# Folding a layer normalisation into the weight behind it, moving the group masks to VectorE, a searched order of work, and filler matmuls

### What does this kernel compute?

```python
x = x + L0_attn(_layernorm(x), ...)     # causal attention, 16 heads, ALiBi
x = x + L0_ffn(_layernorm(x), ...)      # top-1 routing to 8 experts
x = x + L1_attn(_layernorm(x), Wq, Wk)
x = x + L1_ffn(_layernorm(x), weight, disha)

def _layernorm(x, axis=-1, eps=1e-05):
    m = jnp.mean(x, axis=axis, keepdims=True)
    v = jnp.var(x, axis=axis, keepdims=True)
    return (x - m) / jnp.sqrt(v + eps)

def L1_attn(x, Wq, Wk):                 # axis 0 is the batch of 4, axis 1 the 1024 positions;
    q = jnp.einsum('sbd,ed->sbe', x, Wq)   # attention runs over the 4 rows of one position
    k = jnp.einsum('sbd,ed->sbe', x, Wk)
    scores = jnp.einsum('sbd,tbd->bst', q, k) / x.shape[2] ** 0.5
    align = jax.nn.softmax(jnp.tanh(scores), axis=2)
    return jnp.einsum('bst,tbd->sbd', align, x)

def L1_ffn(x, weight, disha):
    result = jnp.einsum('bsd,od->bso', x, weight)
    pooled = x.reshape(*x.shape[:-1], 2, 64).sum(axis=-2)
    return result + pooled @ disha
```

### What was edited?

The last normalisation is no longer applied to the rows. The weight is multiplied by `centre`, the identity less 1/128, on TensorE (`wfc`), which takes the mean out; the product runs on the rows themselves, and `add_out` multiplies its output by the row's reciprocal root. `a1` goes away, and `t4` depends on `mix` alone; `m1`, `p1` and `n1` run beside it and meet it in `add`. The mask moves from GpSimd to VectorE. `list_schedule` tries 1,500 disturbed priorities and keeps the order with the earliest modelled end; the table of durations is new, with a lag of 1500 ns for a gather's landing. TensorE runs 18 filler matmuls behind the experts and 6 more when the first chunk has landed.

```diff
-    return list_schedule(items, 150, 150)
+    return list_schedule(items, 180, 150, 1500)
 ...
+    for trial in range(trials):
+        key = {i: rank[i] + (6000 * rng.standard_normal() if trial else 0.0) for i in items}
 ...
+            i = max((w for w in ways if starts[w] <= first + soon), key=key.get)
 ...
+        if best is None or end < best:
+            best, best_order = end, order
 ...
-              ("te", "act", 1260, ("mixed", DEEP)), ("mask", "pool", 1300, None), ("mixed", "pe", 1100, ("mix", 1)),
-              ("mix", "dve", 3000, None), ("p1", "pool", 1050, None), ("n1", "dve", 750, None), ("a1", "act", 1700, ("t4", DEEP)), ("t4", "pe", 900, ("x4", 1)),
-              ("x4", "act", 620, ("f", DEEP)), ("f", "pe", 1100, ("add", 1)), ("add", "dve", 700, None)]
+              ("mask", "dve", 690, ["te"], None), ("mixed", "pe", 1750, ["mask"], ("mix", 1)), ("mix", "dve", 1400, ["mixed"], None),
+              ("m1", "dve", 1500, ["mix"], None), ("p1", "pool", 1050, ["m1"], None), ("n1", "dve", 520, ["p1"], None),
+              ("t4", "pe", 900, ["mix"], ("x4", 1)), ("x4", "act", 600, ["t4"], ("f", DEEP)), ("f", "pe", 1200, ["x4"], ("add", 1)),
+              ("add", "dve", 1400, ["f", "n1"], None)]
 ...
-            nc.gpsimd.tensor_tensor(ee[:, j % DEEP], ee[:, j % DEEP], samet[:, :].unsqueeze(1).to_broadcast([P, CH, P]),
-                                    ALU.mult).then_inc(em_ready, 1)
 ...
+        def mask(j):
+            dve.wait_ge(ee_ready, j + 1)
+            nc.vector.tensor_tensor(ee[:, j % DEEP], ee[:, j % DEEP], samet[:, :].unsqueeze(1).to_broadcast([P, CH, P]),
+                                    ALU.mult).then_inc(em_ready, 1)
 ...
             last.then_inc(x3_ready, 1)
-            dve.wait_ge(x3_ready, j + 1)
-            moments(1, j)
 ...
-            nc.vector.tensor_tensor(res[:, j % 2, :, :], x2[:, CH * j:CH * j + CH, :],
-                                    psOut.rearrange("p (i d) -> p i d", i=CH), ALU.add).then_inc(res_ready, 1)
+            for i in range(CH):
+                u = CH * j + i
+                last = nc.vector.scalar_tensor_tensor(res[:, j % 2, i, :], psOut[:, P * i:P * i + P], nt[:, 1, 0, u:u + 1],
+                                                      x2[:, u, :], ALU.mult, ALU.add)
+            last.then_inc(res_ready, 1)
 ...
+        nc.tensor.matmul(psBack[:, P:2 * P], centre[:, :], wft[:, :], start=True, stop=True).then_inc(back_psum, 1)
 ...
+        idle_work(psS, 18)
+        pe.wait_ge(y_in[0], 16 * CH)
+        idle_work(psS, 6)
 ...
         def t4(j):
-            pe.wait_ge(xn4_ready, j + 1)
+            pe.wait_ge(x3_ready, j + 1)
 ...
-                last = nc.tensor.transpose(psT4[:, P * i:P * i + P], xn4[:, j % DEEP, i, :], ident[:, :])
+                last = nc.tensor.transpose(psT4[:, P * i:P * i + P], x2[:, CH * j + i, :], ident[:, :])
 ...
-                last = nc.tensor.matmul(psOut[:, P * i:P * i + P], xt4[:, j % DEEP, P * i:P * i + P], wft[:, :], start=True, stop=True)
+                last = nc.tensor.matmul(psOut[:, P * i:P * i + P], xt4[:, j % DEEP, P * i:P * i + P], wfc[:, :], start=True, stop=True)
 ...
-            elif name == "a1":
-                apply_of(1, j)
```

More of the change, by code:

```diff
@@ L1057, in build, with list_schedule @@
             scattered=scattered), r, out)
-def list_schedule(items, hop, soon):
+def list_schedule(items, hop, soon, trials=1):
     for i, (_, _, _, after) in items.items():
         after += [(i[0], i[1] - 1)] if (i[0], i[1] - 1) in items else []
+        after[:] = sorted(set(after))
     followers = {i: [] for i in items}
@@ L1074, in height @@
         return rank[i]
[L1076 to L1088, removed]
+    for i in items:
+        height(i)
+    rng = np.random.default_rng(1)
+    best, best_order = None, None
+    for trial in range(trials):
+        key = {i: rank[i] + (6000 * rng.standard_normal() if trial else 0.0) for i in items}
+        free = dict(dve=0.0, act=0.0, pe=0.0, pool=0.0, lag=0.0)
+        missing = {i: len(items[i][3]) for i in items}
+        ready = {i: items[i][2] for i in items}
+        ways = [i for i in items if not missing[i]]
+        order, end = [], 0.0
+        while ways:
+            starts = {i: max(ready[i], free[items[i][0]]) for i in ways}
+            first = min(starts.values())
+            i = max((w for w in ways if starts[w] <= first + soon), key=key.get)
+            engine, time = items[i][:2]
+            done = starts[i] + time
+            if engine != "lag":
+                free[engine] = done
+            end = max(end, done)
+            order.append(i)
+            ways.remove(i)
+            for f in followers[i]:
+                missing[f] -= 1
+                ready[f] = max(ready[f], done + (hop if items[f][0] != engine else 0))
+                if not missing[f]:
+                    ways.append(f)
+        if best is None or end < best:
+            best, best_order = end, order
+    return best_order
 GROUPS = [(QC * b, QC * b + 1) for b in range(EARLY)] + [(k,) for k in range(QC * EARLY, CHUNKS)]
@@ L1201, in last_plan @@
     XE, DEEP = 4, 2
-    STAGES = [("g", "pool", 5200, None), ("m0", "dve", 1450, None), ("p0", "pool", 1050, None), ("n0", "dve", 750, None), ("a0", "act", 1700, ("mixed", XE)), ("t3", "pe", 900, ("x3", 1)),
-              ("x3", "act", 620, ("s", DEEP)), ("u", "pe", 1100, ("ut", 1)), ("ut", "act", 620, ("s", DEEP)), ("s", "pe", 1100, ("te", 1)),
-              ("te", "act", 1260, ("mixed", DEEP)), ("mask", "pool", 1300, None), ("mixed", "pe", 1100, ("mix", 1)),
-              ("mix", "dve", 3000, None), ("p1", "pool", 1050, None), ("n1", "dve", 750, None), ("a1", "act", 1700, ("t4", DEEP)), ("t4", "pe", 900, ("x4", 1)),
-              ("x4", "act", 620, ("f", DEEP)), ("f", "pe", 1100, ("add", 1)), ("add", "dve", 700, None)]
+    STAGES = [("g", "pool", 5200, [], None), ("landed", "lag", 1500, ["g"], None), ("m0", "dve", 1450, ["landed"], None),
+              ("p0", "pool", 1050, ["m0"], None), ("n0", "dve", 700, ["p0"], None), ("a0", "act", 1650, ["n0"], ("mixed", XE)),
+              ("t3", "pe", 900, ["a0"], ("x3", 1)), ("x3", "act", 600, ["t3"], ("s", DEEP)), ("u", "pe", 900, ["x3"], ("ut", 1)),
+              ("ut", "act", 600, ["u"], ("s", DEEP)), ("s", "pe", 1200, ["ut"], ("te", 1)), ("te", "act", 1260, ["s"], ("mixed", DEEP)),
+              ("mask", "dve", 690, ["te"], None), ("mixed", "pe", 1750, ["mask"], ("mix", 1)), ("mix", "dve", 1400, ["mixed"], None),
+              ("m1", "dve", 1500, ["mix"], None), ("p1", "pool", 1050, ["m1"], None), ("n1", "dve", 520, ["p1"], None),
+              ("t4", "pe", 900, ["mix"], ("x4", 1)), ("x4", "act", 600, ["t4"], ("f", DEEP)), ("f", "pe", 1200, ["x4"], ("add", 1)),
+              ("add", "dve", 1400, ["f", "n1"], None)]
     items = {}
     for j in range(CHUNKS):
-        for at, (name, engine, time, held) in enumerate(STAGES):
-            items[name, j] = (engine, time, 0, [(STAGES[at - 1][0], j)] * (at > 0))
+        for name, engine, time, after, held in STAGES:
+            items[name, j] = (engine, time, 0, [(a, j) for a in after])
             if held and j >= held[1]:
                 items[name, j][3].append((held[0], j - held[1]))
-    return list_schedule(items, 150, 150)
+    return list_schedule(items, 180, 150, 1500)
 LAST_ORDER = last_plan()
@@ L1228, in later_stages @@
     aqk = sb("aqk", [P, D])
-    wft = sb("wft", [P, D])
+    wft, centre, wfc = sb("wft", [P, D]), sb("centre", [P, P]), sb("wfc", [P, D])
     at = sb("at", [P, 2, CW])
@@ L1249, in later_stages @@
     inv = sb("inv", [P, TILES])
-    xn4, xt4 = sb("xn4", [P, DEEP, CH, D]), sb("xt4", [P, DEEP, CW])
+    xt4 = sb("xt4", [P, DEEP, CW])
     res = sb("res", [P, 2, CH, D])
@@ L1266, in later_stages @@
     fold_psum, fold_ready = sem("fold_psum"), sem("fold_ready")
-    ve_ready, nt_ready = ([sem(f"{n}{i}") for i in range(2)] for n in ("ve_ready", "nt_ready"))
+    ve_ready, nt_ready = [sem(f"ve_ready{i}") for i in range(2)], sem("nt_ready")
     root_ready = [sem(f"root_ready{i}") for i in range(2)]
@@ L1270, in later_stages @@
     s_psum, th_ready, ee_ready, em_ready, mix_psum, x3_ready = (sem(n) for n in ("s_psum", "th_ready", "ee_ready", "em_ready", "mix_psum", "x3_ready"))
-    xn4_ready, t4_psum, xt4_ready, f_psum, res_ready = (sem(n) for n in ("xn4_ready", "t4_psum", "xt4_ready", "f_psum", "res_ready"))
+    t4_psum, xt4_ready, f_psum, res_ready, wfc_ready = (sem(n) for n in ("t4_psum", "xt4_ready", "f_psum", "res_ready", "wfc_ready"))
     res_out = [sem(f"res_out{i}") for i in range(2)]
@@ L1348, in root @@
             nc.gpsimd.tensor_tensor(rs[:, z, c], ve[:, z, c], half_pow[:, 0:CH], ALU.pow).then_inc(root_ready[z], 1)
-        def mask(j):
-            pool.wait_ge(ee_ready, j + 1)
-            nc.gpsimd.tensor_tensor(ee[:, j % DEEP], ee[:, j % DEEP], samet[:, :].unsqueeze(1).to_broadcast([P, CH, P]),
-                                    ALU.mult).then_inc(em_ready, 1)
```

(42 more changed lines are left out.)

### Where does the old version spend its time?

The page is one execution under the profiler, slowest core; times in us unless marked ns, Lnnn a source line. Parts: engine busy times, 40 slices in busy tenths (PEclk is TensorE's granted clock), DMA queues, the critical chain, the costliest instruction groups (busy, mean ns, idle before and its releaser), DMA issues. The chain is left out here.

```text
span 698.6 us, 13620 instructions
## 1 busy us (share of the span) xinstructions
PE 528.6 (76%) x4834; PEld 246.1 (35%) x4834; DVE 494.8 (71%) x993; ACT 440.2 (63%) x802; POOL 246.1 (35%) x339
## 2 busy tenths in 40 slices
PE   3674889899999889899889889887565439036775
PEld 2441233332333223333333332321364327024564
DVE  4999778799888888799878879860184406227773
ACT  1970378678878778778777877878252405035774
POOL 2562012222222225322345221234146640588730
PEclk9996599999999999999999999999865559656878
DMA  7389435476325233204132203100322445100013
GB/s 177 97 172 283 100 103 133 125 188 196 98 35 117 57 69 81 57 6 85 38 58 52 55 6 86 43 8 4 87 68 87 129 144 221 61 24 16 8 30 92
DMA packets 66755, 61.11 MB, mean 87 GB/s; under 512 B 12113, under 2 KB 56050, under 8 KB 66676
## 3 DMA queue, kind: packets, MB, share of 16 engines
q1 hardware_dynamic: 58000, 53.97, 30.7%
q10 hardware_dynamic: 6128, 2.90, 1.6%
q0 software_dynamic: 2560, 3.38, 1.6%
HBM read 33.03 MB, written 29.85 MB: 90 GB/s over the span
## 5 line engine op out<-in xcount | busy, mean ns | idle before, releaser
L898 DVE TENSOR_REDUCE neg_max<-bank 128x2 f32<-128x1024 f32 (+2 forms) x320 | 342.0, 1114 | 60.4 <-PE bank L811 56.4
L929 ACT ACTIVATE probs<-ring 128x512 f32<-128x512 f32 (+4 forms) x485 | 302.1, 677 | 72.5 <-PE ring L839 60.0
L839 PE MATMUL ring<-q_operand,k_operand 56*128 56x512 bf16 (+3 forms) x768 | 163.0, 331 | 19.5 <-ACT probs L929 14.9
L860 PE MATMUL sums<-probs,v_all 128*9 128x512 f32 (+3 forms) x1536 | 161.3, 492 | 5.4 <-POOL probs L966 4.0
L966 POOL TENSOR_SCALAR_AFFINE_SELECT probs<-probs 128x512 f32<-128x512 f32 x128 | 80.9, 638 | 211.3 <-ACT probs L929 210.8
L811 PE MATMUL bank<-k_operand,q_operand 54*128 54x512 bf16 (+3 forms) x768 | 142.7, 340 | 7.0 <-DVE v_all L596 5.3
L839 PEld LDWEIGHTS ring<-q_operand,k_operand 56*128 56x128 bf16 x768 | 50.3, 94 | 148.2 <-ACT probs L929 103.3
L805 PE MATMUL bank<-masks 64*128 64x128 bf16 (+2 forms) x768 | 71.4, 225 | 7.0 <-DVE neg_max L898 5.8
L811 PEld LDWEIGHTS bank<-k_operand,q_operand 54*128 54x128 bf16 x768 | 45.8, 97 | 23.6 <-DVE neg_max L898 12.0
L805 PEld LDWEIGHTS bank<-masks 64*128 64x128 bf16 x768 | 36.1, 96 | 41.4 <-DVE neg_max L898 28.8
L1340 POOL DMA_INDIRECT early<-expert_out,back x32 | 32.6, 1018 | 38.7 <-issue 38.7
(11 more groups left out here) (173 smaller groups left out, 660.5 us busy)
## 6 DMA issues: line engine op xcount, KB each, us to landing
q_operand<-q_rows SPq DMA_DIRECT2D x64, 96.0 KB, 3.8
k_operand<-k_rows SPq DMA_DIRECT2D x32, 192.0 KB, 4.5
q_rows<-early SPq DMA_DIRECT2D x36, 128.0 KB, 2.4
k_rows<-early SPq DMA_DIRECT2D x36, 128.0 KB, 2.4
expert_rows<-fill SPq DMA_DIRECT2D x16, 257.0 KB, 4.3
rows<-expert_rows SPq DMA_DIRECT2D x8, 514.0 KB, 6.4
weighted_sums<-osum SPq DMA_DIRECT2D x128, 18.0 KB
sums_in<-in_L_attn_x SPq DMA_DIRECT2D x4, 512.0 KB, 7.5
```

The source lines that it names most:

```text
L839: last = nc.tensor.matmul(psS[:, bank, w * j:w * j + w], k_op[rows, buf, p, P * kb:P * kb + P], q_op[rows, buf, c, p, q0:q0 + w], start=Tr ...
L860: last = nc.tensor.matmul(psO[32 * i:32 * i + HD + 1, q0:q0 + w], v_all[:, n, kb, i, :], probs[:, u % NPROBS, i // 2, i % 2, 0:w], start=u ...
L898: nc.vector.tensor_reduce(neg_max[:, n % 2, slot, kc, :, pairs[0]:pairs[-1] + 1, t % CH], src, AX.X, ALU.max, negate=True).then_inc(a_read, 1)
L929: nc.scalar.activation(dst, src, ACT.Exp).then_inc(ring_read, 1)
```

### What were the times without the change?

| | before |
|---|---|
| median of the timed runs | 701.05 us |
| the profiled execution's own time | 700.41 us |
| its span | 698.6 us |
| busy PE / DVE / ACT / POOL | 528.6 / 494.8 / 440.2 / 246.1 us |
| instructions PE / DVE / ACT / POOL | 4834 / 993 / 802 / 339 |
| PE clock granted, mean over the span | 0.884 of full speed |
| DVE `stats<-early` 128x6 f32<-128x128 f32, x64 | 13.9 us busy, 281 ns mean |
| ACT `xe<-early,nt` 128x128 f32, x32 | 13.0 us busy, 481 ns mean |

### Did it help?

The edit saved 1.1% of the run time.

The changed kernel takes 692.69 us (median of 5 runs, 690.87 to 697.35) against 700.6 us (5 runs, 697.47 to 701.3). The ratio is 0.9892, with a 95% interval of 0.9857 to 0.9928: 7.6 us faster, between 5.0 and 10.0. Ratios and times leave out executions in a slower state of the chip, of which there is one: 704.98 us, in the last experiment.

A forecast was written before the change was run, and what follows sets the result against it. It took the last stage as bound by the gather's rate at first, then by chain length with PE and DVE sharing the backlog. Savings of 6.8 + 2 + 2 and 2.5 gave 13 us: 688 us, range 681 to 694.

The forecast's parts named there:

- the four terms of the sum: Last stage: 6.8 us at the tail, 2 from earlier gathers, 2 from filler matmuls, 2.5 from a shorter backlog.
- Step 1: Last chunk, from mix to closing addition: second normalisation leaves the path, net 6.8 us less at the tail.
- between them lie: Last chunk's 10.4 us from mix to closing addition, told as second moments, root, scales and application, which leave the path.
- Step 2: GpSimd in the last stage: without three masks ahead, the last gather issues some 3.5 us earlier, counted as 2.
- Step 3: TensorE before the first chunk: fillers lift the clock, about 4 us less in its chain, half hidden, so 2.
- of the 4 that were counted on: First chunk's chain: about 4 us less through fillers lifting the clock, of which the gather's rate hides half.
- Step 4: Backlog of the last stage: it becomes shorter, 2.5 us less.
- VectorE near even: VectorE, per chunk: mask costs about 0.7 us and larger addition 0.7, offset by mask stalls that go away.
- the 64 us that were expected behind 613 us: VectorE after 613 us: some 64 us of work, fuller than before, which could run late.
- entered in the sum only as a risk: Searched order from wrong durations makes engines wait and VectorE run late, eating all gain: 704 us; chance of slower 0.04.

The follow-up runs named there:

- the last experiment: The changed kernel with the first three roots on GpSimd each put one gather of four blocks later: 696.5 us (median of six), ratio 0.9935.

### Why the kernel became faster by less than was summed, and partly for other reasons

The prediction said 688 us, 13 less than before; measured are 692.69, 7.6 less by the ratio. The direction and the range held, but of the four terms of the sum one came near its size for a wrong reason, one was too small and two gave nothing that shows in the time. That the time fell into the range is in part luck: the order of the steps, which alone is worth 4.5 us, was in no term.

**The main cause.** The gain comes from the shortened work and the new order together. All of the shortened work (the second normalisation folded, the masks on VectorE, the fillers) in the order of before took 701.77 us (ratio 1.0009), no gain. The new search on the work of before took 695.74 us (0.9936), 4.5 us. Both together give 0.9892, 7.6 us. The last two intervals overlap, so the step from 4.5 to 7.6 is not settled by the times alone; the traces show where it lies. The mix is the addition that ends a chunk's attention, and the closing addition ends the chunk. Lengths in us, one trace each:

| | first gather to end of last mix | from there to end of last addition | from there to the end | the stage |
|---|---|---|---|---|
| before | 84.7 | 11.1 | 3.6 | 99.3 |
| shortened work, old order | 82.9 | 13.3 | 3.6 | 99.8 |
| old work, new search | 80.4 | 10.5 | 3.6 | 94.5 |
| both (the change) | 81.0 | 5.6 | 3.6 | 90.2 |
| shortened work, old order, second output bank and four output buffers | 80.4 | 7.8 | 6.4 | 94.7 |

The new search brings the last mix about 4 us earlier, with the old work too; in the old order a second output bank, with four output buffers, brings it as early. The part behind it shrinks by 5.5 us only where the work is shortened and the closing additions are placed anew: in the old order five of them stand behind the last mix, 2.44 to 3.35 us apart, and in the new one only two (at 687.53 and 690.59 us), the others having been done between the steps of earlier chunks.

**Step 1: the second normalisation leaves the last chunk's chain, 6.8 us less at the tail.** The size was close, the reason wrong. The last mix to the end of the last addition fell from 11.1 to 5.6 us, 5.5 less. But it was not the normalisation that was waited for last. In the kernel before, five closing additions (L1492) queued behind the last mix through one PSUM bank and two output buffers; these are rows of its VectorE, then the last chunk's copy on ScalarE and its product on TensorE:

```profile
685.35 0.69 DVE L1492 TENSOR_TENSOR res<-early,ring 128x512 f32<-128x512 f32 x1
...
687.35 0.69 DVE L1492 TENSOR_TENSOR res<-early,ring 128x512 f32<-128x512 f32 x1
690.25 0.69 DVE L1492 TENSOR_TENSOR res<-early,ring 128x512 f32<-128x512 f32 x1 [2.21 <-DMA out<-res]
692.32 0.69 DVE L1492 TENSOR_TENSOR res<-early,ring 128x512 f32<-128x512 f32 x1 [1.37 <-PE ring L1663]
...
690.27 0.59 ACT L1771 COPY xt<-ring 128x512 f32<-128x512 f32 x1 [0.81 <-PE ring L1655]
...
693.15 1.13 PE L1663 MATMUL ring<-wft,xt 128*128 128x128 f32 x8 [0.93 <-DVE res L1492]
```

The last chunk, normalised and transposed, was ready at 690.86 us, and its product started 2.3 us later, when the addition ahead of it had freed the bank. So the normalisation was hidden behind the queue, but by these 2.3 us only: by this trace neither a shorter queue nor a shorter chain could have given 5.5 us alone. With the normalisation folded and the order kept, the same stretch grew to 13.3 us. The larger addition (1.13 us for 0.69) is part of each pair of product and addition, 2.44 to 2.51 us for 2.00 to 2.07 where no output buffer was waited for, and one pair took 3.35 us. A second output bank and four output buffers in the same order brought it to 7.8 us and the kernel to 698.55 us (0.9958). The step that failed was reading "between them lie" as "between them is waited for".

**Step 2: masks off GpSimd, 2 us through earlier gathers.** The mechanism was right and the term mis-sized. The last gather's issue came 4.9 us earlier behind the first (45.6 us for 50.5): 3.8 for the three masks of 1.26 to 1.28 us that stood ahead of it, and about 1 for a root less ahead of it in the new order. In the order of before, with the masks gone, it came 3.8 us earlier (46.7 us), and the kernel gained nothing. With only the masks put back on GpSimd in the new order the kernel took 698.99 us (0.9976), 5.9 us slower than the changed one. What was missed is the in-order queue: one mask waited 3.25 us for its input with eight gathers behind it. But that order was searched without masks on GpSimd; in an order searched for them, and with the second normalisation kept, the kernel took 695.74 us. So what the masks are worth depends on the order, and the pieces don't add up to the whole.

That a mask on GpSimd also stalls VectorE is in the trace of the kernel before: an operation of VectorE on four elements beside a mask took 1.25 us in place of 0.16, which the next one took. The first row here is that next one; the others are a root on GpSimd and an operation of VectorE beside it.

```profile
656.37 0.16 DVE L1471 SCALAR_TENSOR_TENSOR nt<-mv,nt 128x4 f32<-128x4 f32 x1
...
664.68 1.01 POOL L1348 TENSOR_TENSOR rs<-ve,half_pow 128x4 f32<-128x4 f32 x1 [2.04 <-DVE ve L1462]
...
664.70 0.19 DVE L1469 TENSOR_TENSOR nt<-nt,rs 128x4 f32<-128x4 f32 x1
```

The Trainium skill, page "SBUF — State Buffer", section "🔬 SBUF: two separate sides", says that a GpSimd operation that reads SBUF and an operation of VectorE with two SBUF inputs take a shared pair of ports as an exclusive lock for the whole instruction. For the mask this trace agrees: the operation's two tensor inputs lie in SBUF, and it ended at 656.34 us, the mask at 656.32. For the root it does not: the operation of VectorE took 0.19 us beside the 1.01 us of the root, though both have two inputs in SBUF. What stalls VectorE is the mask of 512 columns, not every operation on GpSimd.

**Step 3: fillers lift the clock, 2 us.** They gave nothing at the end: without them the kernel took 692.62 us (0.9897). In the first chunk's chain they saved 1.1 us of the 4 that were counted on (its transposes took 0.66 us for 1.11 and its second product 1.44 for 2.07). The clock stood at 0.61 between 615 and 630 us, for 0.50 before. TensorE had its full level in the gap behind the first 18 fillers, fell to the lower one when the other six ran, was back for the first transposes, and fell again at about 621 us in the pauses between the short steps of the first chunk.

**Step 4: a shorter backlog, 2.5 us, with VectorE near even.** VectorE was not near even in effect. From about 55 to 85 us behind the first gather (660 to 690 us) it is busy for 27.25, against 23.29 in the same place of the kernel before:

```profile
655.00:685.00 30.00, 21.43 (x124) 18.54 (x123) 23.29 (x110) 20.84 (x48) 12.94 (x12) 0.83 0.11 27
```

It does 0.69 us of mask and 0.44 more of addition for each chunk. Over the whole stage its busy time rose by only 3.1 us, from 51.7 to 54.8 (the 64 us that were expected behind 613 us are 53.5), but the work has come together at the end. The tail behind the last gather shrank by 4.3 us, less than the 5.5 that its last part alone gave. The term of 2.5 us did not appear.

**What the sum left out.** The first root now follows two gathers of four blocks instead of three, so the first transposes start 13.8 us behind the first gather instead of 20.7. With the first three roots on GpSimd put back behind a further chunk's gathers each, the kernel took 696.5 us (0.9935), about 3 us more, with overlapping intervals. An early start is no condition of a gain either: with the new search on the old work they start later than before, at 24.2 us, and the kernel still gains 4.5 us. The order was entered in the sum only as a risk, and it was a condition of the gain.

**What stays open.** The last stage is 9.2 us shorter in the traces and the kernel 7.6 by the ratio. The first gather starts between 599.1 and 605.1 us in the eight profiled executions. Most of that spread is there before the first step that the change touches, the folding of the weights on VectorE: it starts at 505.1 us in the kernel before, at 511.0 in the changed one, and between 505.6 and 508.3 in the others. It isn't explained by the change's own work, and single profiles can't tell whether part of it is constant. Which of the order's many moves makes the 4.5 us on the old work wasn't tried; the placing of the closing additions does not, since five of them stand behind the last mix there, too.

### What carries over to other kernels?

Before you count a chain as the path, list when each earlier piece of the closing step ran: if they are evenly spaced, look for a queue through a single buffer. Where there is one, shortening the last piece's own chain may move nothing until the queue is placed earlier or given a second buffer. When work is removed from engines that take their steps in a fixed order, search the order again and time the new work in the old order, too, or the gain may read as zero. A short step put into the queue of the engine that issues transfers costs its duration plus its own wait for input, for all transfers behind.

### What did the runs show of the hardware that was not expected?

Filler work did not hold the clock over a pause here. These windows of the changed kernel, 2 us each, have the columns PE, PEld, DVE, ACT and POOL busy, then PEclk, DMA share and GB/s. The first 18 fillers are the first row; the last six are the PE work from 611.56 to 617.05 us, and the first chunk's products come behind:

```profile
599.42 7.94 PE L1606 MATMUL bank<-sel,ident 128*128 128x256 f32 x36
...
608.00:610.00 2.00, 0.00 (x0) 0.00 (x0) 0.00 (x0) 0.00 (x0) 1.70 (x2) 1.00 0.17 42
...
612.00:614.00 2.00, 2.00 (x6) 1.55 (x6) 0.96 (x8) 0.00 (x0) 1.70 (x2) 0.50 0.15 41
...
618.00:620.00 2.00, 0.66 (x4) 0.42 (x4) 0.53 (x5) 1.25 (x4) 1.70 (x2) 1.00 0.12 34
...
622.00:624.00 2.00, 1.65 (x7) 1.66 (x8) 1.21 (x8) 0.81 (x3) 1.72 (x2) 0.50 0.06 16
```

The granted clock was still 1.00, the level of 2.4 GHz, with TensorE idle at 608 us, 0.50 while it was full of fillers at 612, and 1.00 again at 618 with TensorE busy for a third: the level trails what the engine did before, up as well as down. The last six fillers took 5.49 us, 0.46 a matmul record, where the first 18 took 0.22 (7.94 us for 36): they ran at the lower level themselves, and the full level that followed ended during the first chunk's second product.
